# Silu in slot 4 of step 10, copies that begin the sums in steps 11 to 14, first half placed in step 15, gathered in two parts, last step's slots anew

## The edit

It moves work between slots, engines' lists and steps; what is computed stays the same. Silu of the first half goes from slot 2 to slot 4 of step 10. The four copies of x2 into `acc_rows` go from behind the first weight loads to the ends of steps 11 to 14, one each. In step 15 the picked tokens are weighed in slot 2 (7 before), transposed in slot 5 (10) into another bank, and placed in slot 6 (12); GpSimd gathers their rows in two parts of two, ahead of its work on the sums and behind the deviation, and no longer at the end of the step. In step 16 both halves of O are in slot 1, and estimate, OX, x2T, R and r1 are one or two slots later; x2T now goes ahead of its slot's exponentials in every step, and the first inversion of sums moves from slot 4 to 5.

```diff
-        DRAIN = {"O": (1, 2), "statistics": 2, "estimate": 3, "normalise": 5, "OX": 6, "x2T": 7, "R": 8, "r1": 9}
+        DRAIN = {"O": (1, 1), "statistics": 2, "estimate": 4, "normalise": 5, "OX": 8, "x2T": 9, "R": 10, "r1": 11}
...
             for i in range(10, 15):
                 step(Iter(0, i, 4))
+                c = i - 11
+                if c >= 0:
+                    sp.wait_ge(x2_kept, 16 * (NB // 2) + 1)
+                    sp.dma_start(dram["acc"][c], dram["x2"][c // CB][c % CB * 2 * S:(c % CB + 1) * 2 * S, :]).then_inc(acc_set[0], 16)
             sp.wait_ge(ready["U"], NB)
             sp.wait_ge(ready["V"], NB)
             sp.wait_ge(xb_ready, NB)
             for n, name in enumerate(("w1", "w2", "w3")):
                 sp.dma_start(keep["raw"][n], dram[name][0:1].rearrange("o (k p) f -> p (o k) f", p=P)).then_inc(raw_in[n], 16)
-            sp.wait_ge(x2_kept, 16 * (NB // 2) + 1)
-            for c in range(NC2 // 2):
-                sp.dma_start(dram["acc"][c], dram["x2"][c // CB][c % CB * 2 * S:(c % CB + 1) * 2 * S, :]).then_inc(acc_set[0], 16)
...
+            def gather_rows(first, end):
+
+                for m in range(first, end):
+                    nc.gpsimd.indirect_dma_start(
+                        keep["rows"][0][:, m, :], None, dram["x2"][0],
+                        bass.IndirectOffsetOnAxis(ap=keep["rows_now"][0][:, m:m + 1], axis=0)).then_inc(rows_in[0], 16)
...
                 drain = it.fixed and it.i >= NB
+                if it.fixed and it.i == NB - 1:
+                    pool.wait_ge(route.placed, 1)
+                    nc.gpsimd.tensor_copy(keep["rows_now"][0][:], keep["row_of"][:, 0, 0:NC2 // 2]).then_inc(rows_taken, 1)
+                    pool.wait_ge(rows_taken, 1)
+                    pool.wait_ge(x2_kept, 16 * (NB // 2) + 1)
+                    gather_rows(0, 2)
                 if drain and there(it, "O"):
                     inverse_deviation(it, "O")
                 if behind:
                     inverse_sums(it, -2)
                 if there(it, "O") and not drain:
                     inverse_deviation(it, "O")
+                if it.fixed and it.i == NB - 1:
+                    gather_rows(2, 4)
...
                 if behind and not drain:
                     inverse_sums(it, -1)
-                if it.fixed and it.i == NB - 1:
-                    pool.wait_ge(route.placed, 1)
...
-                    for m in range(NC2 // 2):
-                        nc.gpsimd.indirect_dma_start(
...
-                    if t in slot(it)["O"] and there(it, "O"):
-                        n = slot(it)["O"].index(t)
...
+                    for n in range(TT):
+                        if t == slot(it)["O"][n] and there(it, "O"):
...
                         pe.wait_ge(x2_ready, it.lin(1, -1))
+                        if it.fixed and it.i == NB - 1:
+                            pe.wait_ge(route.placed, 1)
                         transposed(it, "OX", x2cur)
...
-                    if only(it, NB - 1, t, 10):
+                    if only(it, NB - 1, t, 5):
                         pe.wait_ge(route.picked, 1)
-                        picks = begin(it, "R")
+                        pe.wait_ge(freed["OX"], uses(it, "OX", 1) + FREED_EARLY["OX"])
+                        picks = bank("OX")
...
                     if t == slot(it)["R"] and there(it, "R"):
-                        if it.fixed and it.i == NB - 1:
-                            pe.wait_ge(route.placed, 1)
...
                 for t in range(NH):
+                    if t == slot(it)["x2T"] and there(it, "OX"):
+                        columns(it, "OX", x2T)
...
-                    first = 4 if ends else 6
+                    first = 5 if ends else 6
...
-                    if only(it, 10, t, 2):
+                    if only(it, 10, t, 4):
                         act.wait_ge(freed["R"], GB + FREED_EARLY["R"])
...
-                    if t == slot(it)["x2T"] and there(it, "OX"):
-                        columns(it, "OX", x2T)
...
-                    if only(it, 15, t, 7):
+                    if only(it, 15, t, 2):
                         weigh_picked(dve, route)
...
-                        if t == 12:
+                        if t == 6:
                             dve.wait_ge(picked_turned, 2)
                             dve.wait_ge(rw2_in, 48)
-                            picks = [bank("R")[:, n * P:(n + 1) * P] for n in range(2)]
+                            picks = [bank("OX")[:, n * P:(n + 1) * P] for n in range(2)]
```

More of the change, by code:

```diff
@@ L555, in step @@
                     inverse_sums(it, -1)
-                if it.fixed and it.i == NB - 1:
-                    pool.wait_ge(route.placed, 1)
-                    nc.gpsimd.tensor_copy(keep["rows_now"][0][:], keep["row_of"][:, 0, 0:NC2 // 2]).then_inc(rows_taken, 1)
-                    pool.wait_ge(rows_taken, 1)
-                    pool.wait_ge(x2_kept, 16 * (NB // 2) + 1)
-                    for m in range(NC2 // 2):
-                        nc.gpsimd.indirect_dma_start(
-                            keep["rows"][0][:, m, :], None, dram["x2"][0],
-                            bass.IndirectOffsetOnAxis(ap=keep["rows_now"][0][:, m:m + 1], axis=0)).then_inc(rows_in[0], 16)
             for i in (-2, -1, 0, 1):
@@ L714, in step @@
                         project(it, "Q", wq, x1T)
-                    if t in slot(it)["O"] and there(it, "O"):
-                        n = slot(it)["O"].index(t)
[L717 to L724, removed]
+                    for n in range(TT):
+                        if t == slot(it)["O"][n] and there(it, "O"):
+                            if n == 0:
+                                begin(it, "O")
+                                pe.wait_ge(attnT_ready, it.lin(NPAIR, -NPAIR))
+                            for g in range(NPAIR):
+                                mm = nc.tensor.matmul(bank("O")[:, n * D:(n + 1) * D], attnT[it.r % 2][:, g, n * P:(n + 1) * P],
+                                                      wo[:, g, :], start=(g == 0), stop=(g == NPAIR - 1))
+                            if n == TT - 1:
+                                mm.then_inc(ready["O"], 1)
                     if t == 5 and there(it, "U") and not hoisted(it):
```

## The program it belongs to

```python
u = einsum('bld,nd->bln', x, B)
h = scan(h[l] = A * h[l-1] + u[l])                        # over the tokens
x = layernorm(x + h @ W.T + b)
q, k, v = rope(x @ Wq.T + bq), rope(ctx @ Wk.T + bk), ctx @ Wv.T + bv
scores = where(|i - j| <= 50, q @ k.T / 4, -1e9)          # 16 heads of 16
x = layernorm(x + softmax(scores) @ v @ Wo.T + bo)
probs = softmax((silu(x @ router_w1) @ router_w2).T)      # 16 experts, over the tokens
weights, tokens = top_k(probs, 64)
weights = weights / (weights.sum(-1) + 1e-9)
y = (silu(x[tokens] @ w1) * (x[tokens] @ w2)) @ w3        # each expert
x = layernorm(x + zeros.at[tokens].add(y * weights))
```

## Baseline

| | |
|---|---|
| time before, median of 3 runs | 1065.95 us (1062.84 to 1069.61) |
| profiled execution, its own time | 1064.09 us |
| its span | 1062.2 us |
| PE busy | 991.0 us (93%) |
| DVE busy | 731.6 us (69%) |
| ACT busy | 592.4 us (56%) |
| POOL busy | 669.5 us (63%) |
| DMA | 142.56 MB, mean 134 GB/s |

### Its profile

One profiled execution on the slowest core, in us unless ns is written; L12 is line 12 of the kernel. 1 busy time (PEld: TensorE's weight loads), 2 busy tenths in 40 slices (PEclk: granted clock), 3 DMA queues, 4 the chain that ended last, 5 costly groups with the idle time before them and its releaser, 6 DMA issues.

```text
span 1062.2 us, 21270 instructions
## 1 busy us (share of the span) xinstructions
PE 991.0 (93%) x6436; PEld 845.5 (80%) x6436; DVE 731.6 (69%) x2170; ACT 592.4 (56%) x1234; POOL 669.5 (63%) x782
## 2 busy tenths in 40 slices
PE   5699999999999999889999999999999999999990
PEld 4577887788878787658888888888888888888880
DVE  5678888888868998856645686656566656765633
ACT  1255556565556555556656565555555566555642
POOL 6456666666656666356757665766666667676543
PEclk9899999999999999989999999999999999999995
DMA  6443344434333433535666766665686666666736
GB/s 193 100 101 99 99 109 103 101 99 105 101 90 90 105 84 72 182 113 152 209 168 149 159 144 145 152 155 143 156 230 147 157 142 163 137 162 138 185 53 178
DMA packets 114918, 142.56 MB, mean 134 GB/s; under 512 B 15104, under 2 KB 88064, under 8 KB 114688
## 3 DMA queue, kind: packets, MB, share of 16 engines
q1 hardware_dynamic: 86192, 105.37, 34.2%
q0 software_dynamic: 24576, 33.57, 18.4%
q10 hardware_dynamic: 4048, 2.42, 0.8%
HBM read 90.70 MB, written 29.36 MB: 113 GB/s over the span
## 4 chain that ended last, share of the span: by engine, by line
PE 52%; DMA 1%; ACT 1%; POOL 1%; issue 1%; DVE 0%; ACTq 0%; POOLq 0%; SPq 0%
PE attn L1401 17%; PE gate_bank L1401 16%; PE value_bank L1401 16%; PE turn_bank L1411 2%; DMA last<-acc_rows 0%; ACT last L1642 0%; DMA acc_rows<-y,slots_now 0%; DMA rows<-x_rows,rows_now 0%; PE attn L1484 0%; POOL rows L1328 0%; PE attn L1458 0%; DVE stats L1679 0%; DVE hidden L1672 0%; ACTq L1646 0%; ACT w_hi L1534 0%
## 5 line engine op out<-in xcount | busy, mean ns | idle before, releaser
L1346 POOL DMA_INDIRECT acc_rows<-y,slots_now x128 | 205.6, 1606 | 138.1 <-issue 75.2
L812 ACT ACTIVATE probsT<-scoreT 128x356 f32<-128x356 f32 x256 | 117.5, 467 | 136.9 <-PE scoreT L633 111.0
L1672 DVE TENSOR_TENSOR hidden<-gate,value_bank 128x512 f32<-128x512 f32 x128 | 87.8, 686 | 151.2 <-ACT gate L1547 149.1
L982 DVE CUSTOM_DVE_ANT_0 scored<-score,band 128x178 f32<-128x178 f32 x512 | 149.5, 336 | 57.1 <-PE score L604 53.5
L1547 ACT ACTIVATE gate<-gate_bank 128x512 f32<-128x512 f32 x128 | 76.6, 598 | 182.3 <-PE value_bank L1401 170.6
L1401 PE MATMUL attn<-w_hi,h_hi 128*128 128x256 f32 x512 | 146.1, 285 | 0.2
L1401 PE MATMUL attn<-w_hi,h_lo 128*128 128x256 f32 x512 | 143.2, 280 | 0.0
L1401 PE MATMUL attn<-w_lo,h_hi 128*128 128x256 f32 x512 | 143.2, 280 | 0.0
L604 PE MATMUL score<-k_stack,q_stack 96*128 96x178 f32 x512 | 123.6, 324 | 7.8 <-DMA q_stack<-low_q 4.1
L604 PEld LDWEIGHTS score<-k_stack,q_stack 96*128 96x128 f32 x512 | 88.7, 193 | 37.0 <-DVE nmax L982 16.1
L633 PE MATMUL scoreT<-q_stack,k_stack 97*128 97x356 f32 x256 | 116.8, 457 | 0.0
(11 more groups left out here) (219 smaller groups left out, 2373.6 us busy)
## 6 DMA issues: line engine op xcount, KB each, us to landing
arena<-in_w SPq DMA_DIRECT2D x96, 512.0 KB
k_stack<-high_k SPq DMA_DIRECT2D x128, 64.0 KB, 2.2
q_stack<-high_q SPq DMA_DIRECT2D x126, 64.0 KB, 2.3
arena<-in_xT SPq DMA_DIRECT2D x16, 256.0 KB, 2.9
arena<-in_x SPq DMA_DIRECT2D x16, 256.0 KB, 3.2
arena<-in_cT SPq DMA_DIRECT2D x16, 256.0 KB, 3.6
k_stack<-low_k SPq DMA_DIRECT2D x64, 64.0 KB, 2.2
x_rows<-x2cur SPq DMA_DIRECT2D x16, 256.0 KB
```

The costliest lines, as they stand in the source:

```text
L812: nc.scalar.activation(probsT[g % 2][:, u % HG, :, :].rearrange("p a s -> p (a s)"), scoreT[u % 2][:, 0:2 * SPAN], ACT.Exp, scale=1.0 / DH ...
L982: op = nc.vector.tensor_tensor_reduce(scored[t % 2][:, q, :], score[t % 2][:, q * SPAN:(q + 1) * SPAN], band[:, q, :], -1.0, BIG, ALU.add, ...
L1346: nc.gpsimd.indirect_dma_start(dram["acc"][c], bass.IndirectOffsetOnAxis(ap=now[:, m:m + 1], axis=0), y[m][:], None, compute_op=ALU.add).t ...
L1672: nc.vector.tensor_tensor(hidden[f % 2][:], gate[f % 2][:], value_bank[f % 2][:], ALU.mult).then_inc(hidden_ready, 1)
```

## Measured

Change in run time: -0.35%.

| | before | after |
|---|---|---|
| median | 1063.8 us (13 runs) | 1060.38 us (13 runs) |
| lowest to highest | 1062.38 to 1069.61 us | 1058.06 to 1064.33 us |
| ratio of after to before | | 0.9965, 95% interval 0.995 to 0.9981 |
| span of the profiled execution | 1062.2 us | 1058.1 us |
| PE busy in it | 991.0 us | 989.6 us |

The change makes the kernel faster by 0.35% by the ratio, which is 3.7 us of 1063.8; the two medians are 3.4 us apart. The forecast was 9 us; the measured time lies in the forecast range, the gain is less than half of the sum. (The median of before has moved from 1065.95 to 1063.8 us with ten more runs.)

The account below looks back on a forecast made before the run. TensorE's slots are held up at a few points up to the border of the blocks; behind it the experts are TensorE bound. Terms of 3, 1.5 and 4.5 us sum to 9, from 1065.95 to 1057 us, range 1052 to 1063.

Parts of the forecast that it names:

- That the first block's gain reaches the end: Border of the blocks: experts run nearly gapless and TensorE bound from 467.24, so the first block's loss reaches the end almost whole.
- The way to the other side: Copies in steps 11 to 14 delay maxima by up to 2.10 us, four times; early gathers make OX 3 us late: 1068 us.
- Step 10, Silu later, 3 us: Step 10: in slot 4 the query's copy is already out and two slots of matmuls cover Silu; about 3 us less.
- Step 15, 1.5 us less: Step 15: most of the 2.10 us maxima wait goes, early gathers give part back at OX; about 1.5 us less net.
- Step 16, 4.5 us less: Step 16: the 2.66 us rows wait goes, deviation comes earlier, fewer slow matmuls, O as one piece; about 4.5 us less.
- the gathers held up the deviation of the last O: Step 16: gathers end GpSimd's list at 455.75 and only then comes the deviation, 8 us after the sums began their last product.

## Afterwards

### Why the prediction was partly right

The forecast was 1057 us, a gain of 9 us made of 3 in step 10, 1.5 in step 15 and 4.5 in step 16, the last step of the first block. Measured are 1060.38 us against 1063.8: by the ratio (0.9965, interval 0.995 to 0.9981) a gain of 3.7 us. The way was right, and the time lies in the range of 1052 to 1063 us; but the kernel before, at 1063.8, lay only 0.8 us outside that range, so this says little. Two of the three terms were wrong, and the reasons of the third held only in part.

**The main cause of the measured gain** is the last step: from the transposition of x2 (the layer's second norm) in step 15 to the experts' first matmul it takes 17.83 us, 22.02 before; a kernel that differs from the changed one only in step 10 took 18.48. TensorE's clock fell in this stretch in both kernels (0.69 and 0.62 in the windows of 5 us from 455 and 460 before, 0.50 and 0.91 in those from 445 and 450 changed), so the clock does not make the 4.19 us. Two parts of the change make it, the last step's new slots and the token rows gathered early, and neither makes all of it alone.

With the new slots taken back and the rest of the change kept, that stretch was 20.27 us and the time that of the kernel before (ratio 0.9999, interval 0.9982 to 1.0015). With the new slots alone in the kernel before it was 20.89 us (ratio 0.9987, interval 0.9967 to 1.0007). With the early routing and gathers taken back it was 20.67 us. So the early gathers without the slots are worth 1.75 us of it and the slots alone at most 1.13, part of which can be the clock; with both it is 4.19.

The output projection O, its norm and the router's product R on one side, and the gathered rows on the other, both end just ahead of the border of the blocks, and each hides what the other would give. With the early rows but O cut in two and R's input copied behind ScalarE's exponentials, it takes 5.10 us from the last transposition of x2 to the experts, 3.63 with the new slots; with the new slots but late gathers, TensorE waits 2.36 us for the rows. In time it is shown only that the slots are needed: with the gathers taken back the ratio was 0.9975 (interval 0.9958 to 0.9992), which is not told apart from 0.9965.

**That the first block's gain reaches the end**: right. From the experts' first matmul to the end it takes 594.96 us before and 595.08 after. The way to the other side that the forecast named did not come true: from the router's logits in step 10 to the transposition of x2 in step 14, where the moved copies now run, it takes 111.14 us, 111.52 before.

**Step 10, Silu later, 3 us: this step failed.** At the same clock the slot is worth nothing in its stretch. The forecast was that in slot 4 the query's copy would go ahead of Silu and two slots of matmuls would cover it, so that TensorE's waits of 1.41 and 0.69 us and the slow matmuls behind them would go. I missed that ScalarE's copy of the maxima in slot 5 stands behind Silu on its list, and that the attention matmuls in slot 6 wait for that copy: 2.30 us, where it had been 1.41 and 0.69 us (the two waits were 2.10 together). Silu with its two table loads takes ScalarE 4.5 us in either slot. I had also taken the slow matmuls behind the wait for part of its price. They were the clock of that one execution: with Silu put back in slot 2 the stretch from O to the logits took 11.45 us, in slot 4 it took 11.54; an execution of each order in which the granted clock fell took 13.06 and 13.08 us. It fell so in one of three profiled executions with Silu in slot 2 and in one of five in slot 4, too few to say that the slot changes how often. Of how many matmuls run slow at a kernel's start, the Trainium skill's page "TensorE: Matmul & The Clock Gate" (section "Part 1: The HAM clock gate") says that "it's run-variable"; here, in the middle of a kernel, the same holds, with 13.06 us in one execution and 11.45 and 11.46 in two others with Silu in the same slot.

Of the table loads, the Trainium skill's page "ScalarE: Activation LUTs" (section "What ACT_TABLE_LOAD costs") has one at about 1283 ns; the trace agrees with 1.28 us for each of the two. That page of the Trainium skill adds a drain of about 1380 ns to every switch to a different set; here ScalarE is idle for no more than 0.02 us ahead of either load and behind it, so in this case the measurement decides against that part.

**Step 15, 1.5 us less: this step failed.** It was made of a gain, the shorter wait for the transfer of the softmax's maxima, and of a smaller price for the early gathers. The gain came: with the copies gone earlier that wait fell from 2.10 us to 0.44, and with the old routing kept and the copies early to 0.39; the step then took 21.06 us against 22.33 (the latter with a clock of 0.67 in the window from 440), 1.27 us less. The price was mis-sized. With the routing early and all gathers behind the deviation (GpSimd's part of the layer norm, which x2 waits for) the step took 21.27 us. With two gathers ahead of it, as in the change, it took 22.03 and 22.05 us in two variants with the clock at 1.00 up to the window from 435. So at that clock 1.0 of the 1.27 us is given back.

In the changed kernel's own execution GpSimd finishes the deviation at 444.26 for 441.58, and TensorE waits 2.05 us for x2, not 1.10. The routing's work in earlier slots (the picked tokens weighed on VectorE and transposed on TensorE) delays TensorE as well, to which the forecast gave no term: from the first half of O to the second it takes 5.06 to 5.08 us in all five kernels that have it early and 3.90 to 3.91 in the three that have it late. By the end of the step most of that is made up again (21.27 us against 21.06). That the step took 23.29 us there, longer than before, is the clock too, granted at 0.86 and 0.80 in the windows from 420 and 425 at its beginning. And with all gathers behind the deviation, O of step 16 waited 3.08 us for the sums behind the gathers: no further gain in time (ratio 0.9976).

**Step 16, 4.5 us less: right in size (4.19), but one of its reasons failed and one was missing.** The wait for the rows (2.66 us) and the slow transposition behind it (1.97 us, now 1.04) went as forecast, though the clock fell at another place instead, behind the wait for x2 (0.50 in the window from 445). O in one piece shortened the chain: from its start to x2's normalisation on VectorE it is 6.17 us for 7.23. What failed is that the gathers held up the deviation of the last O. In the kernel before, ScalarE's estimate and GpSimd's deviation that needs it stand as follows, ScalarE's line first:

```profile
455.80 0.20 ACT L161 ACTIVATE guess_O<-log_O 128x2 f32<-128x2 f32 x1
...
456.20 0.23 POOL L167 TENSOR_SCALAR rstd_O<-mv_O 128x2 f32<-128x2 f32 x1 [0.44 <-issue]
```

The last gather had ended at 455.75, ahead of the estimate, and the deviation follows the estimate's start by 0.40 us, as it does in the changed kernel, where the gathers are long over and it begins at 456.63. So it comes no sooner.

What was missing is a term for the places of OX (the transposition of x2), of x2T (its copy on ScalarE) and of R: from the last OX to the experts it is 3.63 us for 5.84, half of the 4.5. Of these 2.21 us 1.47 are the order, as it took 5.10 with the old slots put back at full clock; the rest went with a low clock in the kernel before (0.62 in the window from 460). That the size fits is therefore in part luck.

What stays open: in sum the early routing and gathers bring 0.6 us between OX of step 14 and the experts in one pair of executions (41.73 us without them, 41.12 with) and 1.2 against another execution with the same two steps (40.53), and the ratios of 0.9975 and 0.9965 are not told apart. The execution without them has a stall of ScalarE of about 2 us with no cause that its profile names. What the early copies are worth in time is not shown, as no kernel had them alone or was without them alone. How the slots' worth divides between O in one piece and the order behind it is also open: the kernel that kept only O had a ratio of 0.9975 (interval 0.9955 to 0.9995), but 20.96 us in the stretch of its one profiled execution, in which the clock fell twice.

### What to carry to other kernels

When work is moved on an engine that runs its list in order, look for the first thing behind it that another engine waits for; moving Silu two slots exchanged waits of 2.10 us in sum for one of 2.30. When an engine's work starts right behind another's transfers, look for what else it needs: the deviation that began 0.45 us after the last gather was waiting for ScalarE's estimate. Five microseconds of gathers moved ahead on GpSimd end a wait for the rows and begin one for what stood behind: count both. And a slow stretch of TensorE in one trace can be the clock of that execution; a term that rests on it should be seen in a second one.

### What the runs showed of the hardware

TensorE's clock fell behind waits of 2 us and less, in some executions and not in others. Behind a wait of 1.64 us in step 14 the windows from 420 and 425 were granted 0.86 and 0.80 in the changed kernel, 1.00 and 1.00 in the kernel before. In step 10 the same order of work with the same waits (1.41 and 0.69 us) was followed by a granted clock of 0.83 over ten microseconds in one execution and of 1.00 in two others, and the stretch took 13.06, 11.45 and 11.46 us. The windows of the changed kernel around its wait of 2.05 us for x2, which ends at 445.19:

```profile
440.00:445.00 5.00, 2.49 (x21) 1.60 (x13) 3.76 (x20) 3.40 (x9) 3.97 (x10) 0.90 0.10 28
445.00:450.00 5.00, 4.81 (x29) 3.62 (x30) 3.36 (x17) 2.51 (x5) 4.32 (x6) 0.50 0.34 106
450.00:455.00 5.00, 5.00 (x37) 3.71 (x36) 2.31 (x6) 2.99 (x8) 0.12 (x1) 0.91 0.02 4
455.00:460.00 5.00, 4.36 (x40) 2.82 (x38) 3.79 (x12) 3.99 (x12) 2.54 (x8) 1.00 0.00 2
```

TensorE had been busy for 2.49 of the 5 us ahead, and the next 5 us ran at 0.50, the lower of its two levels (1.2 of 2.4 GHz); the four transpositions at 445.19 took 1.12 us, 0.66 at full speed. One fall of this kind moved a stretch by 1.2 to 1.6 us (22.03 and 23.29 us in step 15, 11.45 and 13.06 in step 10), as much as single parts of this change are worth. So a part is told apart here only where the runs' intervals or several executions agree.
